# A two-batch attention and feed-forward block rewritten in three stages, with Strassen's products in the attention and DMA transposes

**Profile.** One profiled execution on the slowest core, in us unless ns is written; L12 is line 12 of the kernel. 1 busy time (PEld: TensorE's weight loads), 2 busy tenths in 40 slices (PEclk: granted clock), 3 DMA queues, 4 the chain that ended last, 5 costly groups with the idle time before them and its releaser, 6 DMA issues.

```text
span 1553.4 us, 18732 instructions
## 1 busy us (share of the span) xinstructions
PE 1511.0 (97%) x7716; PEld 763.4 (49%) x7716; DVE 708.0 (46%) x1212; ACT 456.0 (29%) x492; POOL 340.5 (22%) x486
## 2 busy tenths in 40 slices
PE   6999989999999999999999999999999999999996
PEld 4554544444544454544555554444444545445543
DVE  6432266654544443333453224766545544433323
ACT  5321023233323232222353110333232322223321
POOL 4322000221222221122352210012222212221221
PEclk9999989999999999999999999999999999999999
DMA  4200012011000001001131100310000110000010
GB/s 127 68 28 14 1 59 81 1 36 46 28 28 28 28 33 50 28 28 55 55 109 42 41 0 1 100 41 28 28 27 28 37 46 28 28 27 28 28 54 27
DMA packets 19813, 61.04 MB, mean 39 GB/s; under 512 B 5168, under 2 KB 5168, under 8 KB 19728
## 3 DMA queue, kind: packets, MB, share of 16 engines
q1 hardware_dynamic: 19728, 59.84, 11.4%
HBM read 43.06 MB, written 16.78 MB: 39 GB/s over the span
## 4 chain that ended last, share of the span: by engine, by line
PE 90%; DVE 6%; ACT 2%; POOL 1%; issue 1%; DMA 1%; POOLq 0%; DVEq 0%; ACTq 0%; SPq 0%
PE ps_b L380 41%; PE ps_c L380 21%; PE ps_a L380 21%; PE ps_a L489 2%; PE ps_c L535 2%; PE ps_c L445 1%; DVE bn L593 1%; DVE region L772 1%; PE ps_c L390 1%; PE ps_b L390 1%; DVE region L742 1%; DMA energy<-in_L_attn_x 1%; PE ps_a L498 1%; DVE col_min L690 0%; DVE energy L753 0%
## 5 line engine op out<-in xcount | busy, mean ns | idle before, releaser
L380 PE MATMUL ps_b<-x_high,region 128*128 128x512 f16 x2048 | 635.7, 380 | 2.5 <-DVE region L794 2.5
L380 PE MATMUL ps_b<-x_low,region 128*128 128x512 f16 x1024 | 389.4, 380 | 0.0
L380 PE MATMUL ps_c<-region 128*128 128x512 f16 (+1 forms) x1632 | 365.7, 381 | 7.4 <-DVE region L764 5.0
L380 PE MATMUL ps_a<-region 128*128 128x512 f16 (+3 forms) x1920 | 359.3, 348 | 1.5 <-DVE region L609 1.5
L380 PEld LDWEIGHTS ps_b<-x_high,region 128*128 128x128 f16 x2048 | 201.9, 99 | 246.0 <-issue 18.4
L380 PEld LDWEIGHTS ps_a<-region 128*128 128x128 f16 x1920 | 180.9, 98 | 171.6 <-DVE region L609 2.1
L1094 POOL TENSOR_SCALAR veps<-mv 128x1 f32<-128x1 f32 x128 | 24.6, 192 | 1063.6 <-DVE mv L599 1063.2
L380 PEld LDWEIGHTS ps_c<-region 128*128 128x128 f16 (+1 forms) x1632 | 157.2, 98 | 194.2 <-DVE region L764 5.9
L593 DVE BATCH_NORM_STATS2 bn<-region 128x6 f32<-128x512 f32 x192 | 123.7, 685 | 71.9 <-POOL region L1138 69.6
L380 PEld LDWEIGHTS ps_b<-x_low,region 128*128 128x128 f16 x1024 | 100.4, 98 | 107.8 <-issue 0.6
L617 DVE TENSOR_SCALAR_CACHE_REDUCE energy<-ps_a 128x512 f32<-128x512 f32 (+2 forms) x80 | 48.6, 608 | 191.7 <-PE ps_a L380 191.7
(11 more groups left out here) (104 smaller groups left out, 1133.1 us busy)
## 6 DMA issues: line engine op xcount, KB each, us to landing
energy<-in_L_attn_x SPq DMA_DIRECT2D x32, 512.0 KB, 3.5
region<-in_L_attn_x SPq DMA_DIRECT2D x32, 512.0 KB, 4.3
out_x<-region SPq DMA_DIRECT2D x32, 512.0 KB, 2.9
region<-in_L_ffn_weight SPq DMA_DIRECT2D x16, 512.0 KB, 3.6
bias_b<-in_L_ffn_bias SPq DMA_DIRECT2D x1, 512.0 KB, 6.7
region<-in_L_ffn_lora_A SPq DMA_DIRECT2D x2, 192.0 KB, 3.0
b_raw<-in_L_ffn_lora_B SPq DMA_DIRECT2D x3, 64.0 KB, 3.9
starts_i<-L_ffn_lora_start_indices SPq DMA_DIRECT2D x1, 0.8 KB, 5.8
```

Source lines behind the costliest of these rows:

```text
L380: mm = nc.tensor.matmul(ps, left[u], right[v], start=first and n == 0, stop=last and n == 2)
```

**Old kernel.**

| | before |
|---|---|
| median of the timed runs | 1555.92 us |
| profiled execution, its own time | 1555.22 us |
| span of the profiled execution | 1553.4 us |
| granted TensorE clock, mean | 0.993 of full speed |
| TensorE busy | 1511.0 us, 97% |
| VectorE busy | 708.0 us, 46% |
| ScalarE busy | 456.0 us, 29% |
| GpSimd busy | 340.5 us, 22% |
| chain that ended last | TensorE 90%, VectorE 6%, ScalarE 2% |
| moved by DMA | 61.04 MB, mean 39 GB/s |

**Reference program.**

```python
def attn(x, gamma):
    energy = einsum('bit,bjt->bij', x, x)                 # 2048 x 2048 for each batch
    attention = softmax(max(energy, -1) - energy)
    return gamma * einsum('bij,bjt->bit', attention, x) + x

def ffn(x, weight, bias, lora_A, lora_B, starts):          # 1024 -> 1024
    y = einsum('bsd,od->bso', x, weight) + bias
    ...                                                    # plus B(A x) of the batch's adapter, rank 16
x = x + layernorm(attn(layernorm(x), gamma))
x = x + layernorm(ffn(layernorm(x), ...))
```

**Change tried.** The kernel is rewritten. A batch now has three stages: energies, attention, feed-forward.

- The blocks of energies are still the lower triangle, in strips of up to 512 columns, but are written to HBM and read back for two row tiles at a time (a strip: its blocks left of the diagonal as rows, the blocks below it as columns, 512 bytes a piece). From the third strip on these loads are issued from ScalarE's queue; all other transfers are on SyncE's.
- The attention takes two row tiles by the full width as a 2x2 block product and does it with Strassen's seven products instead of eight, each of 8 x 3 matmuls with 512 columns. The sums of the left operand are formed on GpSimd, the sums of the right operand once for each batch; VectorE adds each product, times the row's coefficient, to one or two quarters of the result in SBUF, straight from PSUM.
- x, the left operands, the input of the feed-forward product and the weight are no longer transposed by TensorE but by DMA transposes of float16 halves. TensorE keeps a few small transposes for the minima. The left operands go round a ring of three buffers.
- The low-rank product is one matmul for each 512 columns instead of three: the split halves are stacked in the contraction.
- x is loaded four times for each batch, and the residual rows and the split weight pass through HBM.

Its core (shortened, the waits of the core kept where they order the stages):

```diff
-        energy = sb("energy", [P, HT * (NT + 1), P], F32)
+    ed = nc.dram_tensor("energies", (NB, NT, P, S), F32, kind="Internal").ap()
+    wd = nc.dram_tensor("weights", (NB, NK, P, 2 * D), F16, kind="Internal").ap()
+    x1d = nc.dram_tensor("x1_rows", (NB * NP, P, 2, D), F32, kind="Internal").ap()
...
+    ORDER = [(5, 2, 3, 4, 6, 7, 1)] * (NP - 1) + [(3, 4, 6, 7, 1, 5, 2)]
+    INTO = {5: ((0, 0, -1), (0, 1, 1)), 2: ((1, 0, 1), (1, 1, -1)), 3: ((0, 1, 1),), 6: ((1, 1, 1),),
+            4: ((1, 0, 1),), 7: ((0, 0, 1),), 1: ((0, 0, 1), (1, 1, 1))}
...
+            def turn_x(b, t):
+                wait_low_x(sp, f)
...
+                sp.dma_start_transpose(xt[:, t, :, :], xh[:, t, :, :, :].rearrange("p k v n -> p (k v n)")).then_inc(xt_dma[t % 4], DMA)
...
+            def turn_left(h, m):
+                wait_low_left(sp, h)
...
+                n = 2 * m + 2
+                sp.dma_start_transpose(left_t[:, h % 3, 0:n, :], left_flat[:, h % 3, 0:n * P]).then_inc(lt_dma[h % 3], DMA)
...
-                for k in range(NK):
-                    tr = nc.tensor.transpose(ps_xt[t][:, k * P:(k + 1) * P], xs[t % 2][:, k * P:(k + 1) * P], ident[:, :])
-                tr.then_inc(xt_t, 1)
...
+            def attend(b, m, k):
+                h = left_att(b, m, k)
+                ps = begin(("A", b, m, k))
+                pe.wait_ge(lt_dma[h % 3], DMA * (h // 3 + 1))
+                for n in range(NP):
...
+                    lhs = [left_t[:, h % 3, 2 * n + u, :] if n <= m else left[:, h % 3, n, u, :] for u in range(2)]
+                    mm = product(ps, lhs, right_of(k, n), n == 0 and k not in (6, 7), n == NP - 1, k in (6, 7))
+                mm.then_inc(pr_done, 1)
...
+            def add_product(b, m, s):
...
+                for r, h, sign in INTO[k]:
+                    place = acc[:, m % 2, r, h * BANK:(h + 1) * BANK]
+                    c = coef[:, m % 2, 0 if sign > 0 else 1, r:r + 1]
+                    ins = nc.vector.scalar_tensor_tensor(place, bank(key), c, place, ALU.mult, ALU.add)
+                ins.then_inc(ev_done, 1)
...
+            def high_left(h):
...
+                if h >= 3:
+                    act.wait_ge(pr_done, number[left_key[h - 3]] + 1)
...
+                nc.scalar.activation(left[:, h % 3, :, 0, :], source, ACT.Copy).then_inc(lh_done, 1)
...
+            def load_strip(b, m):
+                free_strip(b, m - 2)
+                wait_energies(act, b, COLUMN[m // 2 + 1] - 1)
+                s = strip[m % 2]
+                for r in range(2):
+                    n = 2 * m + 1 + r
+                    act.dma_start(s[:, r, 0:n, :].rearrange("p j n -> p (j n)"), ed[b, 2 * m + r, :, 0:n * P]).then_inc(s_dma[m % 2], DMA)
+                    if m < NP - 1:
+                        act.dma_start(s[:, r, 2 * m + 2:NT, :], ed[b, 2 * m + 2:NT, :, (2 * m + r) * P:(2 * m + r + 1) * P]
+                                     .rearrange("j p n -> p j n")).then_inc(s_dma[m % 2], DMA)
...
+            def left_sum(h):
...
+                nc.gpsimd.tensor_tensor(tmp[:, u % 2, :, :], s[:, r0, q0:NT:2, :], s[:, r1, q1:NT:2, :], op).then_inc(sum_done, 1)
```

More of the change, by code:

```diff
@@ L46, in sandwich @@
     NK = D // P
-    HT = NT // 2
-    KR = NA * R
-    NSTART = starts.shape[0]
+    NP = NT // 2
     LAST = NB - 1
[L51 to L68, removed]
+    KA = 5 * R
@@ new lines, in sandwich @@
+    for b in range(NB):
+        products += [(("E", b, e), e % 5) for e in range(NE)]
+        products += [(("A", b, m, k), BANK_OF[k]) for m in range(NP) for k in ORDER[m]]
+        for i in range(NT):
+            products += [(("F", b, i, c), (2 * i + n) % 5) for n, c in enumerate((1, 0) if i == NT - 1 else (0, 1))]
+    number = {key: n for n, (key, _) in enumerate(products)}
+    bank_of = {key: bank for key, bank in products}
+    before = {key: max((q for q in range(n) if products[q][1] == bank), default=-1) for n, (key, bank) in enumerate(products)}
@@ new lines, in sandwich, with left_att, left_ffn @@
+    LB = 7 * NP + NT
+    def left_att(b, m, k):
+        return b * LB + 7 * m + ORDER[m].index(k)
+    def left_ffn(b, i):
+        return b * LB + 7 * NP + i
+    left_key = {}
+    for b in range(NB):
+        for m in range(NP):
+            for k in ORDER[m]:
+                left_key[left_att(b, m, k)] = ("A", b, m, k)
+        for i in range(NT):
+            left_key[left_ffn(b, i)] = ("F", b, i, 0 if i == NT - 1 else 1)
+    on_pool = {h for h, key in left_key.items() if key[0] == "A" and key[3] in (3, 4)}
@@ L70, in sandwich, with lows @@
+    is_sum = [h for h, key in left_key.items() if key[0] == "A" and key[3] in (5, 2, 6, 7, 1)]
+    sum_number = {h: n for n, h in enumerate(sorted(is_sum))}
+    def lows(h, pool):
+        return sum(1 for g in range(h + 1) if (g in on_pool) == pool)
     x_tiles = x.rearrange("b (t p) d -> (b t) p d", p=P)
+    x_pairs = x.rearrange("b (m r p) d -> (b m) p r d", p=P, r=2)
     out_tiles = out.rearrange("b (t p) d -> (b t) p d", p=P)
+    ed = nc.dram_tensor("energies", (NB, NT, P, S), F32, kind="Internal").ap()
@@ L181, in total_of @@
[L181 to L196, removed]
+        coef = sb("coef", [P, 2, 2, 2], F32)
+        bn = sb("bn", [P, 4, 2, 6], F32)
@@ L204, in sandwich @@
         xh_done = sem("xh_done")
[L205 to L211, removed]
+        xl_even = sem("xl_even")
+        xl_odd = sem("xl_odd")
+        xt_dma = [sem(f"xt_dma{n}") for n in range(4)]
+        pr_done = sem("pr_done")
+        ev_done = sem("ev_done")
+        e_dma = [sem(f"e_dma{n}") for n in range(4)]
+        a_zero = sem("a_zero")
@@ L234, in sandwich @@
[L234 to L238, removed]
+        sum_done = sem("sum_done")
+        lh_done = sem("lh_done")
+        ll_dve = sem("ll_dve")
+        ll_pool = sem("ll_pool")
+        lt_dma = [sem(f"lt_dma{n}") for n in range(3)]
+        cs_done = sem("cs_done")
+        one_t = sem("one_t")
+        rsum_done = sem("rsum_done")
+        rinv_done = sem("rinv_done")
@@ L373, in _, with begin @@
+            store_out(LAST, NT - 2)
+            store_out(LAST, NT - 1)
+            for s in range(2):
+                sp.wait_ge(out_dma[s], DMA * NP * NB)
         @block_of.tensor
         def _(pe):
-            pe.wait_ge(const_ready, 2)
-            def product(ps, left, right, first, last):
+            pe.wait_ge(const_ready, 3)
+            def begin(key):
+                if before[key] >= 0:
+                    pe.wait_ge(ev_done, before[key] + 1)
+                return bank(key)
@@ L379, in product @@
+            def product(ps, lhs, rhs, first, last, onto=False):
                 for n, (u, v) in enumerate(((0, 0), (0, 1), (1, 0))):
[L380 to L391 removed]
@@ new lines, in product, with energy @@
+                    mm = nc.tensor.matmul(ps, lhs[u], rhs[v], start=first and n == 0, stop=last and n == 2,
+                                          skip_group_check=onto)
+                return mm
+            def energy(b, e):
+                c, j = CHUNKS[e]
+                n = min(4, j + 1 - 4 * c)
+                ps = begin(("E", b, e))[:, 0:n * P]
+                if c == 0:
+                    pe.wait_ge(xt_dma[j % 4], DMA * ((b * NT + j) // 4 + 1))
+                for k in range(NK):
+                    mm = product(ps, [xt[:, j, 2 * k + u, :] for u in range(2)],
+                                 [xt[:, 4 * c:4 * c + n, 2 * k + u, :] for u in range(2)], k == 0, k == NK - 1)
+                mm.then_inc(pr_done, 1)
@@ new lines, in transpose_b, with lora @@
+            def transpose_b(b):
+                pe.wait_ge(b_sel_done, b + 1)
+                if b:
+                    pe.wait_ge(rmin_done, b * NP)
+                    pe.wait_ge(diff_done, b * (NP - 1))
+                pe.nop(nofuse=True)
+                for t in range(NK):
+                    tr = nc.tensor.transpose(ps_min[0:KA, t * P:(t + 1) * P], b_sel[:, t, :], ident[:, :])
+                tr.then_inc(b_t, 1)
+            def lora(b, w):
+                if w == 0:
+                    pe.wait_ge(a_done, b + 1)
+                    pe.wait_ge(b_done, b + 1)
+                for h in range(2):
+                    if w:
+                        pe.wait_ge(weff_done, 2 * NK * b + 2 * w - 1 + h)
+                    nc.tensor.matmul(ps_min[:, h * BANK:(h + 1) * BANK], b_st[0:KA, w * P:(w + 1) * P],
+                                     a_st[0:KA, h * BANK:(h + 1) * BANK], start=True, stop=True).then_inc(lora_ps, 1)
@@ new lines, in transpose_minima @@
+            def transpose_minima(b, m):
+                s = strip[m % 2]
+                pe.wait_ge(s_dma[m % 2], strip_loads(b, m))
+                if m:
+                    pe.wait_ge(rmin_done, b * NP + m)
+                else:
+                    pe.wait_ge(weff_done, 2 * NK * (b + 1))
+                tr = nc.tensor.transpose(ps_min[:, 0:P], s[:, 1, 2 * m, :], ident[:, :])
+                if m < NP - 1:
+                    pe.wait_ge(cm_done, b * (NP - 1) + m + 1)
```

(186 more changed lines are left out.)

1597 lines of the change are left out of this document (778 added, 819 removed).

**Outcome.** Slower: a run takes 14.2% more time than it did.

| | before | changed |
|---|---|---|
| median of the timed runs | 1555.32 us | 1776.60 us (1771.09 to 1778.28) |
| ratio, 95% interval | | 1.1419 (1.1391 to 1.1447) |
| profiled execution, its own time | 1555.22 us | 1771.09 us |
| span of the profiled execution | 1553.4 us | 1769.3 us |
| granted TensorE clock, mean | 0.993 | 0.904 |

The page of the changed kernel: busy time by engine, the DMA queues (q1 SyncE's, q10 ScalarE's), HBM traffic and the chain that ended last. They answer to the earlier trace rows.

The account below looks back on a forecast made before the run. TensorE was taken to bound the kernel: 1282 us of work after the change, 42 us of idle time kept and 60 us for new waits and lost clock gave 1385 us, between 1315 and 1510 us.

Parts of the forecast that it names:

- TensorE's work: Whole kernel: fewer matmuls and small operations cut TensorE's work by 229 us, to 1282 us.
- the term for new waits: Strip changes, later start of the first energies and clock lost after pauses: 60 us together.
- 42 us of idle time as before: Whole kernel: TensorE's idle time of 42 us was kept unchanged, before new waits.
- the attention's ring of three operand buffers: Attention: a product lasts 5.2 us; the ring leaves 10.3 us for high half, low half and DMA transpose.
- VectorE was put at 24 us and GpSimd at 23 us: Attention: for two row tiles of 36 us, both engines were estimated to fit.
- A transpose was given 7.5 us: Attention: some 7.5 us left after both halves, enough if a transpose costs like a load, without strip loads beside it.
- "stay": Energies and feed-forward: matmul counts by columns unchanged, 1632 and 1536 for both batches.
- The clock: TensorE: clock lost after pauses, included in the 60 us with strip changes and the later first energies.
- The way to the other side that was named: Attention ring: a 512 KB transpose takes some 16 us, adding 300 us, about 1620 us; chance of slower 0.10.
- The bytes: DMA: plain traffic some 180 MB, about 530 us of transfer, with 75 MB of transposes beside it.
- 1324 us: Whole kernel: time from TensorE's 1282 us of work plus 42 us idle, before new waits.

**Why the prediction was wrong.**

The forecast was 1385 us, between 1315 and 1510 us, and a chance of 0.89 of faster; the changed kernel takes 1776.6 us against 1555.3 us, a seventh longer.

- **The main cause: rounds of waits between in-order engines set the pace where TensorE should.** The changed kernel interleaves the work on several tiles in the queues of VectorE, GpSimd and ScalarE so that the next tile's preparation stands behind unrelated work on an earlier one. In the feed-forward stage a row tile took 18.9 us in the first batch and 13.0 us in the second, where TensorE's products need 10.3. With that preparation moved to the front and six buffers for the residual rows instead of four, a tile took 10.8 and 10.6 us and the kernel 1650.5 us. Moved to the front with four buffers it took 1806.5 us, since the result of an older tile then waited for a load that waited for a buffer. With the preparation of the weight and the handover from energies to attention reordered as well the kernel took 1563.5 us, with the same products, sums, transposes and bytes. There TensorE had waited 56.7 us for VectorE's sum of weight and adapter, queued behind the energies, and 55.1 us for minima of a strip whose load was queued behind a transpose; 26.0 and 7.6 us are left. So 213 of the 221 us lost against the kernel before go away with the order of work and the depth of one set of buffers.

- **TensorE's work: right.** 229 us fewer were reckoned from the counts of matmuls, to 1282 us at the full clock. The products are there as counted (6176 instructions, 5888 by columns); the small operations are 144, not 116, some 4 us. Busy time was 1409.3 us since the clock was lower (below). Strassen's attention itself took 310 and 320 us for 290 us of matmuls.

- **The step that failed: the term for new waits, 60 us.** The forecast was 1282 us of work, 42 us of idle time as before, and 60 us for new waits and the clock lost by them. These 60 measured 445 in the profiled execution: 318 us more of idle time and 127 us of busy time over the 1282; with 1282 and 42 that is the span of 1769 us. The waits had been checked only for the attention's ring of three operand buffers; there the sum held. VectorE was put at 24 us and GpSimd at 23 us of each two row tiles; they measured 23.6 and 21.6 us (188.60 / 8 and 173.18 / 8), and the two row tiles took 39 and 40 us instead of 36. A transpose was given 7.5 us and landed in 3.7 to 3.9 us (medians of the two attention stages; the longest took 9.8). But the energies and the feed-forward stage were said to "stay", from the number of their matmuls, with 42 us of idle time. Their queues were rewritten too. TensorE's idle time became 360 us, and 302 of it lie outside the attention: 180 in the energies with the handover, 122 in the feed-forward stage. In these stages no round of waits was set against TensorE's time for a tile.

- **The clock: its cost was named but not sized by itself.** After an idle time of TensorE of 5.78 us the granted clock was 0.50 (808.4 to 811.4 us) and its weight loads came 0.43 us apart, the distance of 512 columns at 1.2 GHz, and then 0.215 us at 2.4 GHz. The timeline of the changed kernel shows it:

```profile
809.25 0.15 PEld L529 LDWEIGHTS ring<-even,rings 128*128 128x128 f16 x1 [0.28 <-issue]
...
809.67 0.15 PEld L529 LDWEIGHTS ring<-even,rings 128*128 128x128 f16 x1 [0.28 <-issue]
810.10 0.15 PEld L529 LDWEIGHTS ring<-even,rings 128*128 128x128 f16 x1 [0.28 <-issue]
```

  Such a wait is thus paid a second time. Not every one is: after 0.84 us of idle time at 1670 us, 23 matmuls took 5.12 us, the pace of the full clock. The kernel with everything reordered runs the same 6320 instructions in 1351.5 us of busy time instead of 1409.3: 58 us come back as clock once waits are gone.

- **The way to the other side that was named did not happen.** It was a transpose of 16 us. The medians of the transposes lay at 4.1 to 5.5 us, and with plain copies in their place throughout the feed-forward stage (one run) the kernel took 1772.4 us, the same. The bytes came as reckoned (187 MB to and from HBM, 180 forecast, and 76 MB of transposes, 75 forecast). They kept the DMA engines busy for 56% of the span, some 990 us, where the rate of the kernel before would give some 780. In the feed-forward stage they were no limit: reordered, it moved 209 GB/s against 132. In the other stages this was not tried.

- **Why it ends level and not at 1324 us even when reordered.** TensorE is still idle 213 us, and pays some 70 us over 1282 for the clock (1351.5 - 1282). The start is part of it: the first energies waited 15.5 us for the first transposed x and 28 us in all. Others are 47.5 us for transposed left operands, 18.3 us in two waits for the transposed weights, 43.5 us for VectorE's adding of Strassen's products, 26.0 us for the sum of weight and adapter, and 24.5 us for row minima. Whether a better order takes these away too was not tried.

- **Still open:** the split between the three places is by difference of runs (126 us feed-forward, 87 us weight preparation and handover on top of it); the 42 us put down to the handover come from a kernel that held the unhelpful feed-forward order as well, and the handover was not run alone. Six buffers with the old feed-forward order were not run either, nor the part of ScalarE's order that came in with the buffers. What loading the strips through ScalarE's queue is worth was not tried either.

**What to carry to other kernels.**

Before believing a sum of TensorE's work, write down for every stage the longest closed round of waits, from an operation of one tile to the same operation of the next, through all in-order queues and buffer releases, and compare it with TensorE's time for a tile; stages whose arithmetic stays but whose queues are rewritten belong to it. Work that feeds the next product goes ahead of work that only finishes an older tile, and its input buffers must be deep enough that the load does not wait for that older tile. When no engine is near full in a stage and a transfer is named as the last to come, ask when the transfer was issued, and what it stood behind.

**What the runs showed of the hardware that was not expected.**

- VectorE and GpSimd slowed each other on sums of float32 operands in SBUF. In the changed kernel's timeline a VectorE sum of two 128x512 operands took 0.69 us when GpSimd was quiet at its start and 1.63 us when GpSimd's sum had begun 0.55 us before. GpSimd's sum of that size took 1.26 to 1.27 us where no VectorE sum was in work at its start and 1.61 to 1.78 us where one was. Of the 128x1024 low halves of the left operand, those with GpSimd quiet took 1.23 us and those begun 0.44 us after a GpSimd sum 2.99 us; the mean over all 80 was 1.77 us:

```profile
240.19 0.69 DVE L754 TENSOR_TENSOR bias_b<-xio 128x512 f32<-128x512 f32 x1 [0.55 <-ACT xio L1021]
...
243.47 1.64 POOL L1234 TENSOR_TENSOR bias_b<-xio 128x512 f32<-128x512 f32 x1 [1.47 <-DVE region L767]
244.03 1.63 DVE L754 TENSOR_TENSOR bias_b<-xio 128x512 f32<-128x512 f32 x1
```

- A DMA transpose held SyncE's queue while it was issued: 1.2 to 7.7 us in the changed kernel (median 1.5 us over the 144 of left operands), where a plain load of 512 KB held it for 0.4 to 1.2 us (median 0.7 us over 32). Nothing behind it was issued meanwhile. In the kernel with six buffers a transpose whose issue began at 760.41 us held the queue for 4.79 us, and the next transfer was issued at 765.30 us.
